# Histogram from the moment dst has landed, one-hots with the edge column innermost, and a pipeline emptied at each piece's end in L2

### Which function is being tuned?

```python
edge_index = jnp.stack([src, dst])
h = jnp.maximum(_layernorm(x, axis=-1), 0.0)
x = x + _L0_gnn_ref(h, L0_gnn_W, L0_gnn_b, src, dst)          # mean over a node's edges, matmul, relu
h = jnp.maximum(_layernorm(x, axis=-1), 0.0)
x = x + _L1_gnn_ref(h, L1_gnn_Wq, L1_gnn_Wk, L1_gnn_Wv, L1_gnn_Wo, edge_index)   # attention
h = jnp.maximum(_layernorm(x, axis=-1), 0.0)
x = x + _L2_gnn_ref(h, edge_index, edge_attr_16, L2_gnn_W1f, ...)
h = jnp.maximum(_layernorm(x, axis=-1), 0.0)
x = x + _L3_gnn_ref(h, edge_index, L3_gnn_w, L3_gnn_fc_w, L3_gnn_fc_b, L3_gnn_bias)  # attention
```

```python
fwd_in = jnp.concatenate([x_future, x_past, edge_attr], axis=1)
flow_fwd = _mlp(fwd_in, W1f, b1f, W2f, b2f)
fwd_agg = jax.ops.segment_sum(flow_fwd, future, num_segments=x.shape[0])
bwd_in = jnp.concatenate([x_past, x_future, edge_attr], axis=1)
flow_bwd = _mlp(bwd_in, W1b, b1b, W2b, b2b)
bwd_agg = jax.ops.segment_sum(flow_bwd, past, num_segments=x.shape[0])
```

### What does the change do?

The setup block is merged into the histogram block, and much of its VectorE work is put behind the histogram. The histogram waits for the dst ids only (each id array has a semaphore of its own; only the padding is memset before they are loaded). One-hots are laid out `[P, value, column]` in place of `[P, column, value]`: VectorE compares against `iox`, in which each value stands 8 times; the histograms take 8 columns at a time, the ranks still 4; TensorE reads the one-hots with a stride. The float copy of the low bits and its transposes move into the course of the histogram. In L2 the steps of a piece are run to the end before the next piece is begun (`piece_steps`).

```diff
-            def __init__(self, name, c, low, high, depth):
-                self.low, self.high, self.depth = low, high, depth
-                self.A = [sb(f"{name}A{u}", [P, GC, P], BF16, c) for u in range(depth)]
-                self.B = [sb(f"{name}B{u}", [P, GC, NB], BF16, c) for u in range(depth)]
+            def __init__(self, name, c, low, high, depth, columns):
+                self.low, self.high, self.depth, self.columns = low, high, depth, columns
+                self.A = [sb(f"{name}A{u}", [P, P, columns], BF16, c) for u in range(depth)]
+                self.B = [sb(f"{name}B{u}", [P, NB, columns], BF16, c) for u in range(depth)]
 
             def make(self, dve, g):
-                u, at = g % self.depth, slice(g * GC, (g + 1) * GC)
-                dve.tensor_tensor(self.A[u][:, :, :], self.low[:, at].unsqueeze(2).to_broadcast([P, GC, P]),
-                                  iob[:, :].unsqueeze(1).to_broadcast([P, GC, P]), ALU.is_equal)
-                return dve.tensor_tensor(self.B[u][:, :, :], self.high[:, at].unsqueeze(2).to_broadcast([P, GC, NB]),
-                                         iob[:, 0:NB].unsqueeze(1).to_broadcast([P, GC, NB]), ALU.is_equal)
-
-        def split_ids(dve, link, ids, low32, lowf, low, high):
-
-            link(dve.tensor_scalar(low32[:, :], ids, P - 1, None, ALU.bitwise_and))
-            if lowf is not None:
-                dve.tensor_copy(lowf[:, :], low32[:, :])
-            link(dve.tensor_copy(low[:, :], low32[:, :]))
-            link(dve.tensor_scalar(low32[:, :], ids, 7, None, ALU.arith_shift_right))
-            link(dve.tensor_copy(high[:, :], low32[:, :]))
+                u, n, at = g % self.depth, self.columns, slice(g * self.columns, (g + 1) * self.columns)
+                dve.tensor_tensor(self.A[u][:, :, :], self.low[:, at].unsqueeze(1).to_broadcast([P, P, n]), iox[:, :, 0:n], ALU.is_equal)
+                return dve.tensor_tensor(self.B[u][:, :, :], self.high[:, at].unsqueeze(1).to_broadcast([P, NB, n]), iox[:, 0:NB, 0:n],
+                                         ALU.is_equal)
+
+            def count(self, pe, g, bank, first, last):
+                for j in range(self.columns):
+                    ins = pe.matmul(bank[:, 0:NB], self.A[g % self.depth][:, :, j], self.B[g % self.depth][:, :, j],
+                                    start=first and j == 0, stop=last and j == self.columns - 1, skip_group_check=True)
+                return ins
+
+        def split_ids(dve, link, ids, low32, high32, low, high):
+
+            dve.tensor_scalar(low32[:, :], ids, P - 1, None, ALU.bitwise_and)
+            link(dve.tensor_scalar(high32[:, :], ids, 7, None, ALU.arith_shift_right))
+            dve.tensor_copy(low[:, :], low32[:, :])
+            link(dve.tensor_copy(high[:, :], high32[:, :]))
...
-                        pe.matmul(psum[0][:, 0:NB], A[:, j, :], B[:, j, :], start=False, stop=False, skip_group_check=True)\
+                        pe.matmul(psum[0][:, 0:NB], A[:, :, j], B[:, :, j], start=False, stop=False, skip_group_check=True)\
                           .then_inc(self.counted, 1)
                         R = psum[4 + h % 2][:, j * NB:(j + 1) * NB]
                         pe.matmul(R, self.Of[h % 2][:, j, :], self.base[n % 2][:, :], start=True, stop=False, skip_group_check=True)
-                        ins = pe.matmul(R, self.tied[h % 2][:, j, :], B[:, j, :], start=False, stop=True, skip_group_check=True)
+                        ins = pe.matmul(R, self.tied[h % 2][:, j, :], B[:, :, j], start=False, stop=True, skip_group_check=True)
...
-                    dve.wait_ge(s_ids, 64)
-                    split_ids(dve, link, idso[0][:, :], low32, lowf, low[0], high[0])
-                    dve.sem_inc(s_lowf, 1)
-                    for g in range(GR):
-                        if g >= 4:
-                            dve.wait_ge(s_hist, g - 3)
-                        hots0.make(dve, g).then_inc(s_hot, 1)
...
+                        for k in range(2):
+                            dve.memset(idso[k][P - 32:P, EPART:NC], PAD).then_inc(s_pad, 1)
+                        dve.wait_ge(s_iota, 2)
+                        dve.tensor_copy(iof[:, :], ioi[:, :])
+                        dve.tensor_copy(iox[:, :, :], ioi[:, :].unsqueeze(2).to_broadcast([P, P, HG]))
+                        link(dve.tensor_copy(iop[:, :], iopi[:, :]))
+                        dve.tensor_scalar(dump[:, :], iop[:, :], float(ER), None, ALU.add)
+                        dve.tensor_scalar(firstpos[:, :], iop[:, :], float(NC), -1.0, ALU.mult, ALU.add)
+                        dve.tensor_scalar(iopm[:, :], iop[:, :], -1.0, None, ALU.add)
+                        dve.tensor_scalar(ident[:, :], iof[:, :], iop[:, 0:1], None, ALU.is_equal)
+                        for t in (w0, w1, wo, w2, w1n, w2n, w3a):
+                            ins = dve.memset(t[:, :], 0.0)
+                        ins.then_inc(s_blank, 1)
+                        dve.wait_ge(s_ids[0], 32)
+                        split_ids(dve, link, idso[0][:, :], low32, high32, low[0], high[0])
+                        for g in range(HR):
+                            if g >= 3:
+                                dve.wait_ge(s_hist, g - 2)
+                            hist0.make(dve, g).then_inc(s_hot, 1)
+                            if g == 4:
+                                dve.tensor_copy(lowf[:, :], low32[:, :]).then_inc(s_lowf, 1)
+                        dve.memset(Xs[:, :, :], 0.0).then_inc(s_xzero, 1)
+                        dve.memset(zero[:, :], 0.0).then_inc(s_zero, 1)
+                        dve.memset(ones[:, :], 1.0)
+                        dve.memset(eps[:, :], 1e-5)
+                        dve.tensor_scalar(identb[:, :], iof[:, :], iop[:, 0:1], None, ALU.is_equal)
+                        dve.tensor_scalar(tri[:, :], iof[:, :], iop[:, 0:1], None, ALU.is_gt)
+                        dve.tensor_scalar(below[:, :], iof[:, :], iop[:, 0:1], None, ALU.is_lt)
+                        link(dve.tensor_scalar(earlier[:, 0, :], iof[:, :], iop[:, 0:1], -1.0, ALU.is_le, ALU.mult))
+                        dve.tensor_scalar(shift[:, :], iof[:, :], iopm[:, 0:1], None, ALU.is_equal)
+                        dve.tensor_copy(earlier[:, 1:GC, :], earlier[:, 0:1, :].to_broadcast([P, GC - 1, P]))
+                        dve.wait_ge(s_ids[1], 32)
+                        dve.wait_ge(s_lowf, 1)
+                        split_ids(dve, link, idso[1][:, :], low32, high32, low[1], high[1])
+                        dve.wait_ge(s_hist, HR)
+                        node_tables(dve, s_counts, s_sums, link, 0, psum[0][:, 0:NB], psum[2][:, 0:NB], psum[3][:, 0:NB], c1)
+
+                    @block.tensor
+                    def _(pe):
+                        for g in range(HR):
+                            pe.wait_ge(s_hot, g + 1)
+                            hist0.count(pe, g, psum[0], g == 0, g == HR - 1).then_inc(s_hist, 1)
+                            if g == 8:
+                                pe.wait_ge(s_lowf, 1)
+                                turned0.pe(pe)
+                        table_sums(pe, s_counts, s_sums, 0, 2)
...
-                        if t < GR:
-                            if t >= 2:
-                                dve.wait_ge(s_hist1, t - 1)
-                            hots1.make(dve, t).then_inc(s_hot1, 1)
+                        if t < GR and t % 2:
+                            g = t // 2
+                            if g >= 2:
+                                dve.wait_ge(s_hist1, g - 1)
+                            hots1.make(dve, g).then_inc(s_hot1, 1)
...
+            def piece_steps():
+
+                for i in range(PC):
+                    for q in range(PG + 2):
+                        t = i * PG + q
+                        yield t if q < PG else None, t - 1 if 1 <= q <= PG else None, t - 2 if q >= 2 else None
...
                 @block.tensor
                 def _(pe):
-                    for t in range(GT + 2):
-                        if t < GT:
+                    for t, h, o in piece_steps():
+                        if t is not None:
...
-                        h = t - 1
-                        if 0 <= h < GT:
+                        if h is not None:
                             pe.wait_ge(s_feat, h + 1)
...
-                        o = t - 2
-                        if 0 <= o < GT:
+                        if o is not None:
```

More of the change, by code:

```diff
@@ L26 @@
 GC = 4
+HG = 8
 GR = NC // GC
@@ L121, in gnn_kernel @@
         iof = sb("iof", [P, P], F32)
-        iob = sb("iob", [P, P], BF16)
+        iox = sb("iox", [P, P, HG], BF16)
         iop = sb("iop", [P, 1], F32)
@@ L145, in gnn_kernel @@
         tailb = sb("tailb", [P, D], F32)
[L147 to L193, removed]
@@ L349, in dve_step @@
                     dve.tensor_tensor(self.prod[:, :, :], psum[4 + h % 2][:, 0:GC * NB].rearrange("p (c b) -> p c b", c=GC),
```

(98 more changed lines are left out.)

### What did one profiled run look like?

One profiled execution on the slowest core, in us unless ns is written; L12 is line 12 of the kernel. 1 busy time (PEld: TensorE's weight loads), 2 busy tenths in 40 slices (PEclk: granted clock), 3 DMA queues, 4 the chain that ended last, 5 costly groups with the idle time before them and its releaser, 6 DMA issues. The chain is left out here.

```text
span 14667.1 us, 94505 instructions
## 1 busy us (share of the span) xinstructions
PE 4849.5 (33%) x26613; PEld 3291.4 (22%) x26940; DVE 5828.2 (40%) x17287; ACT 2294.5 (16%) x6585; POOL 9939.5 (68%) x10211
## 2 busy tenths in 40 slices
PE   3565555056554200000034545545545401000002
PEld 2444444044443100000012323323323200000002
DVE  7976666166666133333200101001001061565562
ACT  0233333044443000000011111111111100000000
POOL 0377777777777577777576676776766645777773
PEclk9877777577887555555555555555555555555555
DMA  0122222211221122222111111111111143222221
GB/s 12 33 60 47 51 47 51 71 54 54 57 58 45 28 53 55 54 54 54 30 34 25 30 27 30 27 25 30 27 25 30 21 153 13 70 72 78 70 70 47
DMA packets 902045, 685.63 MB, mean 47 GB/s; under 512 B 670168, under 2 KB 827992, under 8 KB 894360
## 3 DMA queue, kind: packets, MB, share of 16 engines
q1 hardware_dynamic: 571952, 487.83, 11.5%
q0 software_dynamic: 326560, 191.43, 7.9%
q10 hardware_dynamic: 3016, 0.31, 0.0%
HBM read 373.74 MB, written 305.14 MB: 46 GB/s over the span
## 5 line engine op out<-in xcount | busy, mean ns | idle before, releaser
L571 POOL DMA_INDIRECT rec<-slot,place x1568 | 1673.2, 1067 | 1032.5 <-DMA slot<-in_edge_attr_dram 554.8
L1239 POOL DMA_INDIRECT flow<-message,turn x1568 | 1502.7, 958 | 848.0 <-issue 470.2
L823 POOL DMA_INDIRECT got<-table,far x1568 | 1539.2, 982 | 495.9 <-issue 477.6
L964 POOL DMA_INDIRECT l1got<-table,far x1568 | 1498.0, 955 | 500.6 <-issue 500.6
L964 POOL DMA_INDIRECT l3got<-table,far x1568 | 1481.0, 944 | 499.7 <-issue 499.7
L1231 POOL DMA_INDIRECT comb<-table,far x1568 | 1480.6, 944 | 477.9 <-issue 477.9
L1054 PE MATMUL banks<-fix_diag,ones 128*128 128x512 f32 x4 | 4.1, 1141 | 4316.0 <-DVE fix_diag L1078 4316.0
L1312 PE MATMUL banks<-ident,comb 128*80 128x128 f32 x1568 | 410.2, 417 | 2215.3 <-DMA comb<-table,far 2215.3
L675 DVE TENSOR_TENSOR_SCAN onward<-banks,tail,onward 128x56 f32<-128x56 f32 x864 | 197.4, 309 | 2196.9 <-ACT message L1298 2196.9
L1054 PEld LDWEIGHTS banks<-fix_diag,ones 128*128 128x128 f32 x4 | 1.0, 310 | 4316.7 <-DVE fix_diag L1078 4316.7
L1020 DVE TENSOR_TENSOR_SCAN l3out<-banks,tail,l3out 128x56 f32<-128x56 f32 x3564 | 804.9, 311 | 0.9
(11 more groups left out here) (311 smaller groups left out, 13453.9 us busy)
## 6 DMA issues: line engine op xcount, KB each, us to landing
sums<-l3out SPq DMA_DIRECT2D x28, 3808.0 KB, 11.4
rank0row<-lows SPq DMA_DIRECT2D x56, 896.0 KB, 4.9
rank1row<-lows SPq DMA_DIRECT2D x56, 896.0 KB
sums<-l1out SPq DMA_DIRECT2D x28, 1120.0 KB, 4.2
spread<-zeros SPq DMA_DIRECT2D x126, 224.0 KB
came<-flow SPq DMA_DIRECT2D x28, 952.0 KB, 6.7
rec<-slot,place POOLq DMA_INDIRECT x1568
got<-table,far POOLq DMA_INDIRECT x1568
```

The lines of the kernel that those rows point to most:

```text
L571: pool.indirect_dma_start(rec, bass.IndirectOffsetOnAxis(ap=place[u][:, j:j + 1], axis=0), slots[u][:, j, :], None).then_inc(s_put[u], 16)
L823: pool.indirect_dma_start(got[i % 3][:, j, :], None, table0, bass.IndirectOffsetOnAxis(ap=far[0][:, i * CW + j:i * CW + j + 1], axis=0))\
L964: pool.indirect_dma_start(self.gots[i % 2][:, j, :], None, self.table, bass.IndirectOffsetOnAxis(ap=far[self.k][:, i * CW + j:i * CW + j + ...
L1239: pool.indirect_dma_start(flow, bass.IndirectOffsetOnAxis(ap=turn[:, at:at + 1], axis=0), message[(i - 1) % 2][:, j, :], None).then_inc(s_ ...
```

### What were the times without the change?

| what | value |
|---|---|
| profiled execution, its span | 14668.93 us, 14667.1 us |
| GpSimd busy | 9939.5 us (68%) |
| VectorE busy | 5828.2 us (40%) |
| TensorE matmul, weight load busy | 4849.5 us (33%), 3291.4 us (22%) |
| ScalarE busy | 2294.5 us (16%) |
| granted TensorE clock, mean | 0.591 of full speed |
| one L2 group of TensorE, from its start to the next one's, by the timeline | 5.6 us |

### Did it help?

Change in run time: -4.4%.

The changed kernel takes 14027.85 us (median of 4 runs, 14021.11 to 14033.33) against 14675.04 us for the kernel before in the same comparison: a ratio of 0.9559, 95% interval 0.9542 to 0.9576, or 647 us less. The profiled span went from 14667.1 to 14019.3 us, 647.8 us less.

A forecast was written before the change was run, and what follows sets the result against it. GpSimd was taken to set the pace after the start, VectorE's one-hots that of the histogram. From 14674 us, 345 (L2), 235 (start) and 30 (less disturbed GpSimd) come off: 14064, say 14060 us, range 13950 to 14210.

The forecast's parts named there:

- main cause: In L2, GpSimd's 13.5 us wait on each of 28 pieces goes, except at the first and last piece: 345 us saved.
- sum of 610 us: Whole kernel: the savings forecast for L2 (345 us), the start (235 us) and GpSimd's less disturbed work (30 us).
- the start: Before GpSimd's first scatter: histogram 211 us in place of 421, some 45 us less waiting and setup, 20 given back: 235 us saved.
- the indirect DMAs: GpSimd's scatters and gathers beside the ranks: shorter one-hots may disturb GpSimd less, 30 us saved.
- the way its term could fail: In the histogram: TensorE's strided reads of the one-hots might set the pace, against the expected 211 us.
- The rank stage: After the start, ranks run at GpSimd's 1.37 us an edge column, idle only by issue; faster one-hots gain nothing directly.
- The way to a slower kernel: In both ranks, strided reads make TensorE's group chain 8 us, exceeding GpSimd's 5.5: 1960 us more, 16020 us; chance of slower 0.02.

### Why was the prediction right, and where its terms were off?

The prediction was 14060 us, in a range of 13950 to 14210; measured were 14027.85. The direction and its main cause hold. The sum of 610 us is closer to the 648 than its terms are, and that is luck: the start brought 58 us less than forecast, and the indirect DMAs 82 us more.

**The main cause.** Before, GpSimd had to wait 28 times, 13.5 us each, to scatter a piece's messages in L2, because the piece's last two groups stood on TensorE behind the transposes of the next piece, which needed that piece's whole gather. On the timeline TensorE stood 75.5 us for a gather, and GpSimd then 13.8 us for the groups left over. With the order of steps in L2 changed alone, the kernel took 352.4 us less (ratio 0.9758, 0.9742 to 0.9775), and 377.8 us in 28 waits became 10.6 us in one. The prediction said 345 us, by this mechanism; it left two waits of 15 us where one of 11 remains. In the full change this is 359.5 of 648 us.

**The start.** The step was: VectorE's one-hots set the pace of the histogram, they double their rate, and so 421 us become 211, with 45 us from the earlier begin and 20 given back: 235 us less. The begin came 50.9 us earlier and 11.8 were given back (both read from the timelines; no run made the start earlier by itself), but the histogram went from 424.6 to 286.9 us, 137.7 less and not 210. This is the term that was mis-sized. VectorE did double its rate (1024 elements in 693 ns against 512 in 682), and its first pairs for 8 columns, before TensorE held it up, followed each other every 1.08 us. That number was the old pair's time halved; the row that the prediction named for it, a comparison of 512 elements in 360 ns, would give 1.27 us for 8 columns and 249 us. But TensorE read the one-hots at a 16-byte stride and took 180 ns a matmul, 1.44 us a group of 8 columns against VectorE's 1.08. The prediction had named this as the way its term could fail, and put no price on it. Over 196 groups that is 196 x (1.44 - 1.08) = 71 us, and VectorE stood still for another 5.4 us while the low bits were transposed in the histogram's course: together they are the 76 us by which the histogram was longer than 211. In a run with 8 more matmuls a group that read the same tiles without a stride, each of these cost 78 ns, so it is the stride that costs. With the first histogram 4 columns at a time, a stride of 8 bytes, VectorE set the pace again at 0.61 us for 4 columns (243.9 us in all; 8 columns in two pairs take 1.22 us where one pair takes 1.08), and the first scatter came 41.7 us earlier still.

**The indirect DMAs.** The step was: shorter one-hots disturb GpSimd less, 30 us. The mechanism holds, the size was off by more than three times: 87.8 us in the scatters of records (1067 to 1011 ns) and 23.8 in the gathers beside the second rank (982 to 966), 111.6 us. With the one-hots of both ranks and of the histogram by src put back in the old layout, the DMAs went back to 1069 and 986 ns and the kernel took 112 us more than the changed one. On the timeline of the first rank a DMA is longer only when it starts inside a comparison: in 300 us before, 86 of 220 started inside one with two SBUF operands and lost 22.1 us together, and after the change 53 of 229 lost 9.8 us, while those that started with VectorE idle lost 0.1 us in 80 before and in 113 after. The price was to be had before: 1067 ns against 958 for the scatters of L2, where VectorE makes no one-hots, is 109 ns, 171 us over 1568 of them; the one-hots, the larger part of those comparisons, fell to about half their time, so about half of it was to be expected.

**The rest of the sum.** The rank stage did stay at GpSimd's pace; GpSimd's waits for a place by VectorE were 17.4 us in 57, each 0.3 us, in the place of as much issue. The way to a slower kernel, TensorE's chain of a rank group at 8 us against GpSimd's 5.5, did not come about, though TensorE did get slower: from 1000 to 1700 us it was busy 576 us in place of 393, and kept up.

### What carries over to other kernels?

Where one engine waits for the last results of a piece, look at what the producer's order puts ahead of them: a software pipeline that runs over the edge between pieces makes the end of one piece wait for the input of the next, and emptying it cost nothing here, where the producer has slack (TensorE still waits 61.6 us for the next gather). When a layout is changed for the engine that writes a tile, price the engine that reads it at the new stride; here the histogram was faster with 4 columns innermost than with 8 (243.9 us against 286.9), though VectorE then needs twice as many instructions. Comparisons of VectorE with two SBUF operands that lie beside GpSimd's DMAs have a second price, the delay of the DMAs that start inside them, even where VectorE itself is far from the critical path.

### What did the runs show of the hardware?

- TensorE reads bf16 at a step of 8 bytes as fast as without one (4 weight loads in 0.30 us in both, a matmul 271 ns in the mean against 278), and at 16 bytes at less than half the rate: 180 ns against 78 ns for a weight load of 128 columns with a matmul of 98, both at a granted clock of 1.00.
- An indirect DMA of GpSimd takes 0.96 us, and up to 1.44 when it starts inside a VectorE comparison with two SBUF operands; when it starts inside a reduction or a product with a PSUM operand it stays at 0.96. Inside comparisons and casts of 1568 columns with one SBUF operand three took 1.40 to 1.62.
- Granted clock from 1000 to 1700 us: 0.72 before (TensorE busy 393 us), 0.53 after (576 us), 0.70 with the old one-hots in the ranks (398 us). What the new layout made of TensorE's work in the ranks came with the lower of the two levels, 1.2 GHz, and matmuls of operands without a stride took longer as well: those of `rank0Of` took 440 ns in place of 347. What part of this is the stride and what the clock, the runs do not tell.
